# Rewriting the tile stage of an adaptive-layernorm and mixture-of-experts block: pairs of tiles, work moved between engines

## The diff under test

- The first norm is applied on ScalarE as scale and bias instead of on VectorE; modulation, cast and subtraction take two tiles at a time. High and low parts of all four pairs have places of their own (in the buffers of the expert weights' split, which are free until the experts start), so the products no longer wait for one another's buffers.
- b2 enters the product on TensorE, as one more matmul with a 64-row operand (high and low part); VectorE's addition is gone, and GELU reads PSUM.
- The residual moves from GpSimd to VectorE; its second instruction also sums the row. GpSimd turns the sum into minus the mean, ScalarE sums the squares of the difference, and GpSimd makes the power. VectorE's second statistics are gone.
- The split of the first two experts' weights moves from the middle of the stage to its end and behind it.
- Input loads stand in order of use. The ga row is stored by one DMA from GpSimd's queue and broadcast in two parts, the first batch's first; sb and cb likewise from SyncE's queue.
- The order of the calls on TensorE is new: half of the matrix product comes behind the first modulation rows, and second transposes and gate products stand between the products of the tiles.

```diff
...
         def store_row(queue, n):
-            for q in range(NC):
-                queue.dma_start(mod_rows[n, :, q * P:(q + 1) * P], row_of[n][q * QUAD:q * QUAD + NB, :]
-                                ).then_inc(mod_stored[n], 16)
+            queue.dma_start(mod_rows[n].rearrange("b (q j) -> q b j", q=NC), row_of[n]).then_inc(mod_stored[n], 16)
+        def broadcast_row(queue, n, b0, b1):
+            queue.dma_start(bc[:, n, b0:b1, :].rearrange("p b d -> p (b d)"),
+                            mod_rows[n:n + 1, b0:b1, :].rearrange("a b d -> a (b d)").broadcast_to([P, (b1 - b0) * D])
+                            ).then_inc(mod_landed[n] if b0 == 0 else rest_landed[n], 16)
...
-            store_mod(GA)
+            for n in (SB, CB):
+                sp.wait_ge(m_read, ROW[n] + 1)
+                store_row(sp, n)
+            sp.wait_ge(ht_lo_done, 2)
+            for b0, b1 in ((0, 1), (1, NB)):
+                for n in (SB, CB):
+                    sp.wait_ge(mod_stored[n], 16)
+                    broadcast_row(sp, n, b0, b1)
             load_unit(FIRST - 1)
-            broadcast(GA)
             sp.wait_ge(lo_ready, 2 * SPLIT)
             load_expert(0, 0)
             load_expert(1, 1)
...
+            def norm_rows(n):
+                a.wait_ge(rstd_done, n // PAIR + 1)
+                if n // PAIR == 2:
+                    a.wait_ge(ht_lo_done, 1)
+                rows = pair_rows[n // PAIR][:, (n % 2) * D:(n % 2 + 1) * D]
+                s.activation(rows, xs[:, n, :], ACT.Identity, bias=less_mean[:, n:n + 1], scale=rstd[:, n:n + 1]
+                             ).then_inc(norm_ready, 1)
...
+            def pair_cast(b):
+                if b == 1:
+                    a.wait_ge(attn_done, NC)
+                a.wait_ge(ht_ready, NC * (b + 1))
+                s.copy(pair_hi[b].rearrange("p c (t m) -> p c t m", t=PAIR),
+                       pair_rows[b].rearrange("p (t c m) -> p c t m", t=PAIR, c=NC)).then_inc(ht_hi_done, 1)
+            def gelu(n):
+                a.wait_ge(y_done, n + 1)
+                if n == 0:
+                    a.wait_ge(gains_ready, 1)
                 if n >= 2:
-                    a.wait_ge(y_done, n - 1)
-                a.wait_ge(ht_ready, NC * (n + 1))
-                s.copy(ht_hi[:, :, (n % 2) * P:(n % 2 + 1) * P], nt).then_inc(ht_hi_done, 1)
-            def gelu(n):
-                a.wait_ge(y_read, n + 1)
-                s.activation(act[:, n % 2, :], act[:, n % 2, :], ACT.Gelu).then_inc(gelu_done, 1)
+                    a.wait_ge(stats2_done, n - 1)
+                s.activation(act[:, n % 2, :], ps_y[:, n % 2, :], ACT.Gelu).then_inc(gelu_done, 1)
+            def squares(n):
+                a.wait_ge(mean2_done, n + 1)
+                s.activation(act[:, n % 2, :], xs[:, n, :], ACT.Square, bias=less_mean2[:, n:n + 1],
+                             accum_out=square2[:, n:n + 1]).then_inc(stats2_done, 1)
...
+            norm_rows(4)
+            norm_rows(5)
             gelu(0)
             read_row(ROW[SB], row_of[SB])
+            read_row_plus_1(ROW[CB], row_of[CB])
+            gelu(1)
+            modulate(2)
+            pair_cast(2)
+            squares(0)
+            norm_rows(6)
+            norm_rows(7)
+            gelu(2)
+            squares(1)
+            gelu(3)
+            copy_h2t(0)
             modulate(3)
-            gelu(1)
-            read_row_plus_1(ROW[CB], row_of[CB])
-            modulate(4)
-            gelu(2)
-            for u in range(2):
-                for h in range(2):
-                    expert_hi(0, u, h)
-            modulate(5)
-            gelu(3)
+            pair_cast(3)
+            squares(2)
+            gelu(4)
+            copy_h2t(1)
+            squares(3)
             read_row(ROW[GB], row_of[GB])
-            modulate(6)
-            gelu(4)
-            modulate(7)
-            copy_h2t(0)
             gelu(5)
-            copy_h2t(1)
+            copy_h2t(2)
+            squares(4)
             gelu(6)
-            copy_h2t(2)
+            copy_h2t(3)
+            squares(5)
             gelu(7)
-            copy_h2t(3)
             copy_h2t(4)
+            squares(6)
             copy_h2t(5)
+            squares(7)
+            expert_hi(0, 0, 0)
             copy_h2t(6)
+            expert_hi(0, 0, 1)
             copy_h2t(7)
+            expert_hi(0, 1, 0)
+            expert_hi(0, 1, 1)
...
-            def ht_lo_part(n):
-                v.wait_ge(ht_hi_done, n + 1)
-                m = slice((n % 2) * P, (n % 2 + 1) * P)
-                d.tensor_tensor(ht_lo[:, :, m], norm[:, n % 2, :].rearrange("p (c m) -> p c m", c=NC),
-                                ht_hi[:, :, m].bitcast(F32), ALU.subtract).then_inc(ht_lo_done, 1)
-            def add_b2(n):
-                v.wait_ge(y_done, n + 1)
-                if n >= 2:
-                    v.wait_ge(x2_ready, n - 1)
-                d.tensor_tensor(act[:, n % 2, :], ps_y[:, n % 2, :], b2_bc[:], ALU.add).then_inc(y_read, 1)
+            def ht_lo_part(b):
+                v.wait_ge(ht_hi_done, b + 1)
+                d.tensor_tensor(pair_lo[b].rearrange("p c (t m) -> p c t m", t=PAIR),
+                                pair_rows[b].rearrange("p (t c m) -> p c t m", t=PAIR, c=NC),
+                                pair_hi[b].bitcast(F32).rearrange("p c (t m) -> p c t m", t=PAIR),
+                                ALU.subtract).then_inc(ht_lo_done, 1)
+            def add_attn(n):
+                v.wait_ge(gelu_done, n + 1)
+                v.wait_ge((mod_landed if n < PAIR else rest_landed)[GA], 16)
+                row = act[:, n % 2, :]
+                link(d.tensor_tensor(row, row, bc[:, GA, n // PAIR, :], ALU.mult))
+                d.scalar_tensor_tensor(out=xs[:, n, :], in0=row, scalar=1.0, in1=xs[:, n, :], op0=ALU.mult,
+                                       op1=ALU.add, accum_out=sum2[:, n:n + 1]).then_inc(x2_ready, 1)
...
-            def second_stats(n):
-                v.wait_ge(x2_ready, n + 1)
-                norm_stats(mv2, n, stats2_done)
...
             attn_lo_part(1)
+            first_stats(1)
             mask_attn(3)
             attn_lo_part(2)
-            v.wait_ge(rstd_done, 1)
-            norm_rows(0)
+            ht_lo_part(0)
             attn_lo_part(3)
-            norm_rows(1)
-            v.wait_ge(x_landed[1], 16)
-            for n in range(NT // 2, NT):
-                norm_stats(mv, n, stats_done)
-            ht_lo_part(0)
+            v.wait_ge(b2_hi_done, 1)
+            d.tensor_tensor(b2_rows[QUAD:, :], b2_raw[QUAD:, :], b2_rows[QUAD:, :].bitcast(F32), ALU.subtract
+                            ).then_inc(b2_ready, 1)
+            bound_gain(GA, 0)
+            first_stats(2)
             ht_lo_part(1)
-            norm_rows(2)
-            norm_rows(3)
-            bound_gain(GA, 0)
-            v.wait_ge(params_landed, 2 * 16)
-            add_b2(0)
+            add_attn(0)
+            first_stats(3)
+            add_attn(1)
             ht_lo_part(2)
-            v.wait_ge(rstd_done, 2)
-            norm_rows(4)
-            add_b2(1)
+            scale_rows(0)
+            add_attn(2)
+            scale_rows(1)
+            add_attn(3)
+            scale_rows(2)
             ht_lo_part(3)
-            norm_rows(5)
-            add_b2(2)
-            ht_lo_part(4)
-            expert_lo(0, 0)
-            expert_lo(0, 1)
-            norm_rows(6)
-            second_stats(0)
-            add_b2(3)
-            second_stats(1)
-            ht_lo_part(5)
-            norm_rows(7)
-            add_b2(4)
-            second_stats(2)
-            scale_rows(0)
-            ht_lo_part(6)
-            add_b2(5)
-            second_stats(3)
-            scale_rows(1)
-            ht_lo_part(7)
-            add_b2(6)
-            second_stats(4)
-            scale_rows(2)
-            add_b2(7)
+            add_attn(4)
             pick(0)
-            second_stats(5)
             scale_rows(3)
             pick(1)
+            add_attn(5)
             pick_hot(0)
-            second_stats(6)
             scale_rows(4)
             pick(2)
-            second_stats(7)
+            add_attn(6)
             scale_rows(5)
             pick(3)
+            add_attn(7)
             pick_hot(1)
             scale_rows(6)
             pick(4)
             scale_rows(7)
             pick(5)
             pick_hot(2)
+            expert_lo(0, 0, (0,))
             place_rows(0, 6)
             pick(6)
-            v.wait_ge(y_done, NT)
...
+            expert_lo(0, 0, (1,))
...
+            expert_lo(0, 1, (0,))
             rows_lo(0, 0)
...
+            expert_lo(0, 1, (1,))
             rows_lo(0, 1)
...
+            def first_rstd(b):
+                n = slice(PAIR * b, PAIR * (b + 1))
+                p.wait_ge(stats_done, PAIR * (b + 1))
+                link(q7.tensor_scalar(rstd[:, n], mv[:, n, 1], EPS, None, ALU.add))
```

(189 more changed lines are left out.)

100 lines of the change are left out of this document (34 added, 66 removed).

## The program it belongs to

```python
mod = (silu(c) @ wmod)                        # 4 x 6*512: sa, ca, ga, sb, cb, gb for each of 4 batches
ga = sign(ga) * max(|ga|, 0.25); gb = sign(gb) * max(|gb|, 0.25)
h = layernorm(x) * (1 + ca) + sa              # x: 4 x 256 x 512 f32 = 1024 rows, 8 tiles of 128 rows
attn = einsum('ds,td->st', w1, w2) * mask     # 512 x 512
x = x + ga * gelu(einsum('bds,st->bdt', h, attn) + b2)
h = layernorm(x) * (1 + cb) + sb
logits = h @ gate.T                           # 32 experts, top 2 of them, softmax of the two
x = x + gb * sum over the two picks of weight * (h @ expert_w.T + expert_b)
```

## Where the time went without the edit

| | before |
|---|---|
| median of 3 runs | 254.87 us |
| profiled execution, its own time | 254.35 us |
| its span in the trace | 252.4 us |
| TensorE (PE) busy | 189.1 us (75%) |
| VectorE (DVE) busy | 191.7 us (76%) |
| ScalarE (ACT) busy | 139.3 us (55%) |
| GpSimd (POOL) busy | 138.6 us (55%) |
| chain of waits, by engine | PE 51%, DVE 25%, DMA 11% |

### Its profile

How to read it: one execution, slowest core, us unless ns; L and a number is a source line. 1 busy time by engine, 2 the same in 40 slices (tenths; PEclk the granted TensorE clock), 3 DMA queues, 4 the chain that set the end, 5 groups by cost and what they waited for, 6 DMA issues and landing times.

```text
span 252.4 us, 3514 instructions
## 1 busy us (share of the span) xinstructions
PE 189.1 (75%) x1034; PEld 137.2 (54%) x1034; DVE 191.7 (76%) x287; ACT 139.3 (55%) x223; POOL 138.6 (55%) x124
## 2 busy tenths in 40 slices
PE   0499499956975487679999999999999999920000
PEld 0387377634754386556677676676776767600000
DVE  0747954399999996633889899798898997725993
ACT  3503549585323103034899799798997998403400
POOL 0002110618998612278858788797887652753671
PEclk9999979995798557557999999999999999995555
DMA  5999919999153569837799999999997520139932
GB/s 155 394 396 384 387 51 339 422 364 374 49 211 101 187 251 369 347 89 244 231 358 352 344 356 361 367 353 370 387 356 285 206 61 21 42 92 354 382 141 83
DMA packets 19470, 66.98 MB, mean 265 GB/s; under 512 B 3472, under 2 KB 3664, under 8 KB 14720
## 3 DMA queue, kind: packets, MB, share of 16 engines
q1 hardware_dynamic: 15136, 57.29, 61.8%
q0 software_dynamic: 4096, 8.40, 10.1%
q10 hardware_dynamic: 224, 1.12, 1.2%
HBM read 60.47 MB, written 10.52 MB: 281 GB/s over the span
## 4 chain that ended last, share of the span: by engine, by line
PE 51%; DVE 25%; DMA 11%; issue 6%; ACT 4%; POOL 1%; SPq 1%; POOLq 0%; DVEq 0%; ACTq 0%
PE ps_m L1108 12%; PE ps_m L1106 12%; PE ps_m L1107 12%; PE ps_t L1263 5%; DVE h L690 3%; DMA bc<-mod_rows 3%; DVE h L688 3%; DMA raw<-y_rows 3%; PE ps_y L1280 2%; DVE w_lo L621 2%; DMA raw<-in_w2t 2%; DVE raw L943 2%; DVE stats L629 2%; PE ps_t L1106 2%; PE ps_t L1107 2%
## 5 line engine op out<-in xcount | busy, mean ns | idle before, releaser
L621 DVE TENSOR_TENSOR w_lo<-raw,w_hi 128x1024 fp32r<-128x1024 f32 x56 | 71.0, 1291 | 14.0 <-ACT w_hi L430 13.5
L430 ACT CAST w_hi<-raw 128x1024 fp32r<-128x1024 f32 x56 | 57.0, 1052 | 6.6 <-DMA raw<-in_w 2.8
L1106 PE MATMUL ps_m<-w_hi,ht_hi 128*96 128x512 f32 x128 | 52.8, 412 | 0.0
L1108 PE MATMUL ps_m<-w_hi,ht_lo 128*96 128x512 f32 x128 | 51.0, 398 | 0.0
L1107 PE MATMUL ps_m<-w_lo,ht_hi 128*96 128x512 f32 x128 | 50.8, 397 | 0.0
L1108 PEld LDWEIGHTS ps_m<-w_hi,ht_lo 128*96 128x96 f32 x128 | 21.0, 164 | 9.0
L1107 PEld LDWEIGHTS ps_m<-w_lo,ht_hi 128*96 128x96 f32 x128 | 21.2, 166 | 6.9
L1106 PEld LDWEIGHTS ps_m<-w_hi,ht_hi 128*96 128x96 f32 x128 | 21.2, 165 | 6.9
L976 POOL TENSOR_SCALAR rstd<-mv 128x1 f32<-128x1 f32 (+1 forms) x10 | 5.1, 508 | 36.1 <-DVE mv L630 36.1
L849 DVE TENSOR_TENSOR ht_lo<-ps_t,ht_hi 128x384 fp32r<-128x384 f32 x32 | 17.7, 552 | 8.0 <-ACT ht_hi L542 5.1
L1019 POOL DMA_INDIRECT attn_hi<-h_rows,slot_at x14 | 16.4, 1174 | 7.5 <-DVE slot_at L826 3.9
(11 more groups left out here) (125 smaller groups left out, 404.3 us busy)
## 6 DMA issues: line engine op xcount, KB each, us to landing
raw<-in_wexp SPq DMA_DIRECT2D x26, 1024.0 KB, 10.8
raw<-in_wmod SPq DMA_DIRECT2D x6, 1024.0 KB, 13.3
bc<-in_wexp SPq DMA_DIRECT2D x6, 1024.0 KB, 10.2
raw<-y_rows SPq DMA_DIRECT2D x8, 512.0 KB, 7.7
bc<-mod_rows SPq DMA_DIRECT2D x3, 1024.0 KB, 5.2
xs<-in_x SPq DMA_DIRECT2D x2, 1024.0 KB, 12.7
h_rows<-h SPq DMA_DIRECT2D x8, 256.0 KB, 2.1
out<-xs SPq DMA_DIRECT2D x8, 256.0 KB, 2.5
```

Source lines behind the costliest of these rows:

```text
L430: s.copy(w_hi[:, u % 2, c, :], slot3(slot)[:, c, :]).then_inc(hi_ready, 1)
L621: d.tensor_tensor(w_lo[:, j % 2, c, :], slot3(slot)[:, c, :], w_hi[:, j % 2, c, :].bitcast(F32), ALU.subtract).then_inc(lo_ready, 1)
L1106: t_.matmul(out_, l_hi(c), r_hi(c), start=(c == 0), stop=False)
L1108: ins = t_.matmul(out_, l_lo(c), r_hi(c), start=False, stop=(c == NC - 1))
```

## On the chip

Change in run time: +4.7%.

The kernel became slower: 267.33 us (median of 4 runs, 266.66 to 268.48) against 255.49 us before (254.44 to 256.22). The ratio is 1.0471 (95% interval 1.0411 to 1.0531). The span of the profiled execution is 264.7 us, 12.3 us more than before. The first slots, at 105.33 us before, come at 115.89 us, and the first expert matmul at 125.89 us instead of 113.26: all of the loss lies ahead of the expert loop.

What follows compares the result with a forecast made beforehand. VectorE was taken to bound the stretch from about 37 us to the first slots. Gains of 4.4 + 8 + 5, about 17 us, less 1.5 us for the moved splits, gave 239 us, range 230 to 248.

Steps and rivals of the forecast that it cites:

- VectorE bounds it: From about 37 us to the first slots at 105.33 us, VectorE works almost without a gap from 48.73 us.
- the ga broadcast: Before 48.73 us: 7.92 us long behind a weight load; GpSimd's residual waits for it, so VectorE idles 4.09 us.
- The moved splits: Splits of two experts ahead of the first rows' low parts, behind the slots; 1.5 us taken back from the gain.
- The net work: VectorE behind 48.73 us: statistics, b2 additions, splits and last norms go, the residual (11.5 us) comes; gain 4.4 us.
- the longer instructions: VectorE's slow instructions between 49 and 82 us shorten as GpSimd keeps only one-element columns; some 8 us gained.
- splits that only moved: Split of two experts, counted as 5.0 us leaving VectorE behind 48.73 us, of which about 1.3 us stays in the stage.
- 5 forecast: Residual starts about 5 us sooner: the ga broadcast's first part is a quarter as large, with no load ahead.
- The expert loop kept its pace: Expert loop, behind the stage: forecast to keep its pace, as TensorE bounds it either way.
- The rival named: Each tile's chain: handovers or table reloads cost about 2 us more per tile than VectorE saves; about 256 us; no separate chance.

## Afterwards

### Why the prediction was wrong

The prediction was 239 us, faster by some 16 us; measured were 267.33 us. The main cause of the slowdown is the order that the change gave to transfers and calls, not the work that it moved. Four edits that keep all of the change's arithmetic and only move calls and transfers, or let one run of loads wait, take the kernel from 267.33 to 243.84 us, below the 255 us of the kernel before.

- **The step that failed**: the prediction said of the stretch up to the first slots that "VectorE bounds it", so that whatever leaves VectorE behind 48.73 us is gained. It held for the kernel before and not for the new one. VectorE's busy time did fall by 13.1 us, but between 45 and 75 us it was busy 11.43 of 30 us (25.31 before) and waited for most of the rest. The sum priced what an engine does and never asked what the new lists put ahead of it.
- **Loads ahead of a store.** The prediction took transfers to matter only through the ga broadcast. The new list gives SyncE's queue six loads of 1 MB in the 7 us before the store of the first tile's second-norm rows. The store then took 17.91 us, and VectorE waited 10.54 us for its buffer. With the expert loads placed behind the stores, and nothing else changed, the first store landed in 5.3 us and the kernel took 260.92 us, 6.4 us less.
- **TensorE's order.** The new list puts a tile's second transposes, which wait for that tile's whole chain up to the second norm, ahead of products of later tiles that are ready. TensorE stood idle 6.54 and 10.61 us there, and resumed with matmuls 0.43 us apart in place of 0.23. With ready products put ahead of those transposes as the only edit, the kernel took 261.60 us (5.7 us less); with the transfers mended first, the same edit brought 11.2 us, from 255.01 to 243.84 us. The prediction left this order out of its sum.
- **The sb and cb rows**, the shift and scale of the second norm. Made and read late, their broadcast landed at 51.5 us and held tile 0's scaling for 3.81 us. Made earlier, they brought 2.5 us alone (264.79 us), and 3.4 us on top of the moved loads (257.48 us).
- **The moved splits** of the first two experts' weights were priced at 1.5 us of VectorE. They cost more, and by another way: the loads of experts 10 and 11, which wait for these splits, left at 118.69 us, just as the first gathers did, and the gather on the chain took 6.28 us where it had taken 3.51 us before. With the loads behind the stores and the sb and cb rows early, holding these two loads until the first rows were in brought the kernel from 257.48 to 255.01 us, 2.5 us.
- **What held.** The net work and the longer instructions taken from VectorE were forecast at 4.4 + 8 = 12.4 us; its busy time fell by 13.1 us. That the two are so near is in part luck, as they do not count the same work: 3.7 us of the forecast are splits that only moved, which the busy time still counts, and the busy time also has what changed ahead of 48.73 us. The 8 us for shorter instructions are borne out: some 9 us, an estimate from the busy times of the lines that ran longer than their shortest beside GpSimd. The largest part is the two scaling instructions of each tile. All sixteen now take 0.75 us each, 12.0 us together, where they took 17.1 us before and the second of the two averaged 1.20 us. The Trainium skill, "SBUF — State Buffer", section "SBUF: two separate sides", says that a VectorE instruction with two inputs in SBUF and a GpSimd instruction that reads SBUF share a port pair, which the one that starts first holds for its whole length. The traces agree: the second scaling took 1.65 us beside GpSimd's work on whole tiles and 0.75 us without it. The residual started at 41.55 us in place of 45.97 us, 4.4 us sooner (5 forecast). The expert loop kept its pace, 138.8 us from its first matmul to the end against 139.1 us before. With the order mended the kernel came within 5 us of the predicted 239 us.
- **The rival named** was slow handovers between engines along each tile's longer chain, or ScalarE reloading tables between GELU and squares, to 256 us. ScalarE loaded a table once ahead of the first GELU (1.28 us), and not again until the exponential behind the stage. The longer chain did cost time, but where TensorE's list made ready products wait for it: with the order mended, the same chain over the same engines ran in a kernel of 243.84 us. Loads ahead of a store, which made VectorE's longest single wait (10.54 us), were not among the rivals.

The four edits add up from 267.33 to 243.84 us in the order in which they were made: 6.4 us (loads behind the stores), 3.4 (sb and cb rows early), 2.5 (next loads held) and 11.2 (products first). In another order the parts differ, as TensorE's order shows (5.7 us first, 11.2 us last). What makes up the 4.8 us that remain to the prediction was not tried. Nor was a like reordering of the kernel before, so how much of the way from 255 to 243.84 us belongs to the work that moved, and how much to a better order, stays open.

### What to carry to other kernels

When a change rewrites engine programs, read the new lists for what stands ahead of each wait, and the queue of each store for how many megabytes were issued just ahead of it: a small store that frees a buffer should not follow a run of bulk loads. On an engine that keeps its order, put calls whose inputs are ready ahead of calls that end another tile's long chain. A fall in an engine's busy time is a gain only as long as that engine still ends the stage in the new order.

### What the runs showed of the hardware that was not expected

- A 256 KB store took 17.91 us behind six 1 MB loads in its own queue and 8.44 us beside the loads from another queue, where it left 7.5 us later. With the expert loads placed behind the stores it took 5.3 us, and the median of the eight stores was 2.2 us.
- ScalarE ran eight GELUs and eight squares in turns with no table load between them. Reading out a row's sum is an instruction of its own: 0.19 us behind each square on ScalarE, 0.08 us behind each fused addition on VectorE.
